# Two silus of a fused attention and feed-forward kernel written with tanh

### Which function is being tuned?

```python
xn = layernorm(x)
s = attention(xn)            # 16 heads, relative keys and values clipped to +-64, then Wo, bo
def ffn(x):                  # q(): FP4 quantise and dequantise, blocks of 16
    gate = q(x) @ q(w_gate).T
    y = q(x) @ q(w_up).T
    h = silu(gate) * y
    return q(h) @ q(w_down).T
out = x + s * silu(ffn(xn))
```

### Which lines change?

Both silus x / (1 + exp(-x)) become x/2 * (1 + tanh(x/2)). The halves are put into the gate and down weights as ScalarE copies them. ScalarE takes the tanh from PSUM, and one VectorE operation adds 1 and multiplies by the PSUM operand, writing the silu to SBUF. The exponentials, the copies of gate and output, the additions of 1, the reciprocals and the two GpSimd products go. `m_free` for gate and down is counted by VectorE. The up product moves from slot 9 to 10, its reader from 10 to 11, and the block maximum of the hidden rows from 14 to 12.

```diff
...
 
 LAG_EXP, LAG_T, LAG_EV, LAG_PV = 2, 4, 5, 10
 
-UNIT_JOBS = {"xq": 7, "gate": 8, "up": 9, "ht": 22, "down": 33, "pvt": 28, "at": 43, "wo": 47}
+UNIT_JOBS = {"xq": 7, "gate": 8, "up": 10, "ht": 22, "down": 33, "pvt": 28, "at": 43, "wo": 47}
 
 BATCH_JOBS = {"xn": 3, "q": 5, "v": 18, "k": 20}
 
...
         t_a, hq = f_g, f_e
         hqT = sb("hqT", [P, 3, P])
         ffn_e = sb("ffn_e", [P, P])
-        ffn_f = sb("ffn_f", [P, P])
-        ffn_gate = sb("ffn_gate", [P, P])
+        ffn_gate = sb("ffn_gate", [P, 2, P])
         pv_q = sb("pv_q", [P, NH, DK])
         rinv = sb("rinv", [P, NH])
         relT = sb("relT", [P, NH, GRP, DK])
...
 
         v_q = [sem("quant_x_vector_steps"), sem("quant_h_vector_steps")]
         g_q = [sem("quant_x_pool_steps"), sem("quant_h_pool_steps")]
-        v_f = sem("silu_reciprocals")
-        g_f = sem("silu_times_up")
-        v_o = sem("output_silu_reciprocals")
-        g_o = sem("output_gates")
+        a_tanh = sem("gate_tanh_ready")
+        a_otanh = sem("output_tanh_ready")
         a_pv = sem("pv_copied")
         v_rel = sem("rel_values_transposed")
         g_att = sem("attention_steps")
...
                 u = due(n, 6)
                 if u is not None:
                     finish_quant(0, u)
-                u = due(n, 13)
-                if u is not None:
-                    pool.wait_ge(v_f, 4 * u + 4)
-                    pool.wait_ge(m_free, JOB[("up", u)] + 1)
-                    pool.tensor_tensor(f_g[:, :], f_g[:, :], f_e[:, :], ALU.mult).then_inc(g_f, 1)
                 u = due(n, 16)
                 if u is not None:
                     quant_t(1, u, f_g[:, :])
                 u = due(n, 20)
                 if u is not None:
                     finish_quant(1, u)
-                u = due(n, 42)
-                if u is not None:
-
-                    pool.wait_ge(v_o, 2 * u + 2)
-                    if u:
-                        pool.wait_ge(g_end, 2 * u)
-                    pool.tensor_tensor(ffn_gate[:, :], ffn_f[:, :], ffn_e[:, :], ALU.mult).then_inc(g_o, 1)
                 v = due(n, 38)
                 if v is not None:
 
...
 
                     y = y_end[:, :]
                     pool.wait_ge(m_free, JOB[("wo", v)] + 1)
-                    pool.wait_ge(g_o, v + 1)
-                    pool.tensor_tensor(y, y, ffn_gate[:, :], ALU.mult).then_inc(g_end, 1)
+                    pool.wait_ge(m_free, JOB[("down", v)] + 1)
+                    pool.tensor_tensor(y, y, ffn_gate[:, v % 2, :], ALU.mult).then_inc(g_end, 1)
                     pool.wait_ge(g_end, 2 * v + 1)
                     pool.wait_ge(s_xe, 16 * (v + 1))
                     pool.tensor_tensor(y, y, x_end[:, :], ALU.add).then_inc(g_end, 1)
...
             def copy_weights(k):
                 job_full(act, "wffn", k)
                 if k < 2:
-                    act.activation(gate_up_w[:, k, :], p_m[:, 0:F], ACT.Copy).then_inc(m_free, 1)
+                    act.activation(gate_up_w[:, k, :], p_m[:, 0:F], ACT.Copy, scale=(0.5, 1.0)[k]).then_inc(m_free, 1)
                 else:
-                    act.activation(down_w[:, 0:2, :].rearrange("p a b -> p (a b)"), p_m[:, 0:2 * P], ACT.Copy)
-                    act.activation(down_w[0:96, 2, :], p_m[0:96, 2 * P:3 * P], ACT.Copy).then_inc(m_free, 1)
+                    act.activation(down_w[:, 0:2, :].rearrange("p a b -> p (a b)"), p_m[:, 0:2 * P], ACT.Copy, scale=0.5)
+                    act.activation(down_w[0:96, 2, :], p_m[0:96, 2 * P:3 * P], ACT.Copy, scale=0.5).then_inc(m_free, 1)
 
             for n in range(SLOTS):
 
...
                     job_full(act, "gate", u)
                     if u:
                         act.wait_ge(g_q[1], 3 * u)
-                    act.activation(f_e[:, :], p_m[:, 0:F], ACT.Exp, scale=-1.0)
-                    act.activation(f_g[:, :], p_m[:, 0:F], ACT.Copy).then_inc(m_free, 1)
+                    act.activation(f_e[:, :], p_m[:, 0:F], ACT.Tanh).then_inc(a_tanh, 1)
                 u = due(n, UNIT_JOBS["ht"] + 1)
                 if u is not None:
                     job_full(act, "ht", u)
...
                 if u is not None:
                     job_full(act, "down", u)
                     if u:
-                        act.wait_ge(g_o, u)
-                    act.activation(ffn_e[:, :], p_m[:, 0:P], ACT.Exp, scale=-1.0)
-                    act.activation(ffn_f[:, :], p_m[:, 0:P], ACT.Copy).then_inc(m_free, 1)
+                        act.wait_ge(m_free, JOB[("down", u - 1)] + 1)
+                    act.activation(ffn_e[:, :], p_m[:, 0:P], ACT.Tanh).then_inc(a_otanh, 1)
                 b = due_batch(n, BATCH_JOBS["xn"] + 1)
                 if b:
                     copy_xnT(b)
...
                 u = due(n, 17)
                 if u is not None:
                     quant_exponent(1, u)
-                u = due(n, 35)
-                if u is not None:
-                    dve.wait_ge(m_free, JOB[("down", u)] + 1)
-                    dve.tensor_scalar(ffn_e[:, :], ffn_e[:, :], 1.0, None, ALU.add).then_inc(v_o, 1)
+                u = due(n, UNIT_JOBS["down"] + 1)
+                if u is not None:
+                    dve.wait_ge(a_otanh, u + 1)
+                    if u >= 2:
+                        dve.wait_ge(g_end, 2 * (u - 2) + 1)
+                    dve.scalar_tensor_tensor(out=ffn_gate[:, u % 2, :], in0=ffn_e[:, :], scalar=1.0, in1=p_m[:, 0:P],
+                                             op0=ALU.add, op1=ALU.mult).then_inc(m_free, 1)
                 v = due(n, UNIT_JOBS["wo"] + 1)
                 if v is not None:
                     job_full(dve, "wo", v)
...
                 u = due(n, 1)
                 if u is not None:
                     quant_max(0, u, xn[:, u, :])
-                for i in range(3):
-                    u = due(n, 10 + i)
-                    if u is not None:
-
-                        dve.wait_ge(v_f, 4 * u + 1)
-                        third = f_e[:, i * F // 3:(i + 1) * F // 3]
-                        dve.reciprocal(third, third).then_inc(v_f, 1)
-                u = due(n, 10)
+                u = due(n, UNIT_JOBS["up"] + 1)
                 if u is not None:
                     job_full(dve, "up", u)
                     dve.tensor_tensor(f_g[:, :], f_g[:, :], p_m[:, 0:F], ALU.mult).then_inc(m_free, 1)
-                u = due(n, 14)
-                if u is not None:
-                    dve.wait_ge(g_f, u + 1)
+                u = due(n, 12)
+                if u is not None:
+                    dve.wait_ge(m_free, JOB[("up", u)] + 1)
                     quant_max(1, u, f_g[:, :])
                 u = due(n, 19)
                 if u is not None:
                     quant_round(1, u)
-                u = due(n, 39)
-                if u is not None:
-
-                    dve.wait_ge(v_o, 2 * u + 1)
-                    dve.reciprocal(ffn_e[:, :], ffn_e[:, :]).then_inc(v_o, 1)
                 v = due(n, RELV_END)
                 if v is not None:
 
...
 
                 u = due(n, 9)
                 if u is not None:
-                    dve.wait_ge(m_free, JOB[("gate", u)] + 1)
-                    dve.tensor_scalar(f_e[:, :], f_e[:, :], 1.0, None, ALU.add).then_inc(v_f, 1)
+                    dve.wait_ge(a_tanh, u + 1)
+                    if u:
+                        dve.wait_ge(g_q[1], 3 * u)
+                    dve.scalar_tensor_tensor(out=f_g[:, :], in0=f_e[:, :], scalar=1.0, in1=p_m[:, 0:F],
+                                             op0=ALU.add, op1=ALU.mult).then_inc(m_free, 1)
                 for e, tab in enumerate((rel_vl, rel_vr)):
                     if n == 13 + 2 * e:
 
```

### Where does the old version spend its time?

The page is one execution under the profiler, slowest core; times in us unless marked ns, Lnnn a source line. Parts: engine busy times, 40 slices in busy tenths (PEclk is TensorE's granted clock), DMA queues, the critical chain, the costliest instruction groups (busy, mean ns, idle before and its releaser), DMA issues.

```text
span 496.7 us, 16840 instructions
## 1 busy us (share of the span) xinstructions
PE 401.9 (81%) x6431; PEld 316.4 (64%) x6431; DVE 379.9 (76%) x999; ACT 377.8 (76%) x765; POOL 339.3 (68%) x432
## 2 busy tenths in 40 slices
PE   3413777998898996989799987988899999998884
PEld 1102555777677684777567775867767676777663
DVE  6798488797679697887679697976688787979742
ACT  2203897989789996889588987887698989888850
POOL 5464547568495968786766958786587868686454
PEclk9999999999899999999899999999799999999995
DMA  6586654367744453467743453668535353535200
GB/s 174 141 157 143 164 155 130 107 199 168 165 113 129 114 177 113 147 178 164 164 122 95 111 167 107 176 164 180 120 110 144 93 168 104 163 97 143 63 13 16
DMA packets 93197, 66.53 MB, mean 134 GB/s; under 512 B 4988, under 2 KB 92862, under 8 KB 93118
## 3 DMA queue, kind: packets, MB, share of 16 engines
q1 hardware_dynamic: 93118, 65.47, 49.9%
HBM read 42.25 MB, written 23.21 MB: 132 GB/s over the span
## 4 chain that ended last, share of the span: by engine, by line
PE 36%; ACT 21%; DMA 13%; issue 13%; POOL 8%; DVE 6%; SPq 3%; DVEq 0%; POOLq 0%; ACTq 0%
PE p_t L1111 10%; ACT pT L717 8%; PE p_pv L1213 8%; DMA d_skew<-d_rows 7%; ACT lrow L709 7%; PE p_rv L1236 4%; DMA win<-d_skew 4%; PE p_s L1185 4%; PE p_m L1275 2%; PE p_m L1288 2%; PE p_m L1111 2%; POOL d_rows L565 2%; DVE lrow L936 1%; ACT pv_sb L791 1%; PE p_m L1149 1%
## 5 line engine op out<-in xcount | busy, mean ns | idle before, releaser
L936 DVE CUSTOM_DVE_ANT_1 lrow<-p_s,win 128x512 f32<-128x512 f32 x240 | 161.2, 672 | 79.6 <-PE p_s L1185 72.3
L709 ACT ACTIVATE lrow<-lrow,mins 128x512 f32<-128x512 f32 x256 | 188.8, 738 | 2.2 <-DVE mins L936 2.2
L1111 PE MATMUL p_t<-ident,lrow 128*128 128x128 f32 x1024 | 159.5, 278 | 29.7 <-ACT pT L717 26.0
L717 ACT ACTIVATE pT<-p_t 128x512 f32<-128x512 f32 x256 | 156.0, 610 | 1.4 <-PE p_t L1111 1.4
L1111 PEld LDWEIGHTS p_t<-ident,lrow 128*128 128x128 f32 x1024 | 117.8, 142 | 57.8 <-issue 32.1
L1185 PE MATMUL p_s<-k_st,q_st 96*128 96x128 bf16 (+1 forms) x640 | 100.7, 256 | 9.2 <-DMA k_st<-d_parts 4.9
L565 POOL TENSOR_TENSOR d_rows<-d_rows,steps 128x512 f32<-128x512 f32 x64 | 82.1, 1283 | 5.0
L562 POOL TENSOR_TENSOR steps<-band,d_rows 128x512 f32<-128x512 f32 x64 | 69.2, 1081 | 11.5 <-ACT d_rows L725 11.4
L1213 PE MATMUL p_pv<-pT,vv 128*9 128x128 f32 x2048 | 69.8, 278 | 0.7 <-ACT pT L717 0.7
L1185 PEld LDWEIGHTS p_s<-k_st,q_st 96*128 96x128 bf16 x640 | 48.3, 98 | 25.3 <-issue 8.3
L1213 PEld LDWEIGHTS p_pv<-pT,vv 128*9 128x9 f32 x2048 | 50.3, 92 | 12.5 <-issue 10.9
(11 more groups left out here) (150 smaller groups left out, 664.9 us busy)
## 6 DMA issues: line engine op xcount, KB each, us to landing
d_skew<-d_rows SPq DMA_DIRECT2D x64, 256.0 KB, 3.3
win<-d_skew SPq DMA_DIRECT2D x32, 512.0 KB, 4.0
win<-d_skew SPq DMA_DIRECT2D x32, 384.0 KB, 3.5
d_parts<-qk_parts SPq DMA_DIRECT2D x12, 224.0 KB, 3.1
k_st<-d_parts SPq DMA_DIRECT2D x8, 336.0 KB
k_st<-d_parts SPq DMA_DIRECT2D x8, 224.0 KB
d_parts<-qk_parts SPq DMA_DIRECT2D x12, 128.0 KB, 3.9
q_st<-d_parts SPq DMA_DIRECT2D x16, 96.0 KB
```

Source lines behind the costliest of these rows:

```text
L709: act.activation(lrow[:, n % LRING, :], lrow[:, n % LRING, :], ACT.Exp, bias=mins[:, n % 8:n % 8 + 1], scale=-1.0).then_inc(a_p, 1)
L717: act.activation(pT[:, n % PRING, :, :].rearrange("p a b -> p (a b)"), p_t[n % 2][:, :], ACT.Copy)\
L936: dve.tensor_tensor_reduce(halves[0], halves[1], rel, -1.0, BIG, ALU.add, ALU.min, mins[:, n % 8:n % 8 + 1]).then_inc(v_l, 1)
L1111: return pe.transpose(dst, src, ident[0:rows, 0:rows])
```

### What were the times without the change?

| | before |
|---|---|
| median of 3 runs | 498.21 us (495.43 to 501.76) |
| the profiled execution | 499.59 us, span 496.7 us |
| TensorE matmul busy | 401.9 us, 81% of the span |
| VectorE busy | 379.9 us, 76% |
| ScalarE busy | 377.8 us, 76% |
| GpSimd busy | 339.3 us, 68% |
| VectorE idle ahead of its pass over the scores (L936) | 79.6 us |
| granted TensorE clock, mean | 0.974 |

### What was expected?

The prediction took TensorE, busy 81% of the span, to bound the loop. From 498 us it took 3 for VectorE and 7 for ScalarE, added 7 for the transpose's wait, got 495 and said 494 us, between 482 and 507.

### Faster or slower?

New time over old: 1.038, so slower.

The changed kernel took 513.7 us, median of 4 runs (512.77 to 515.66), beside 496.82 us before, median of 4 (491.76 to 501.76): a ratio of 1.038 (95% interval 1.0286 to 1.0474). It is slower. The ratio is not that of the medians: it compares the means of the fast runs, 513.96 and 495.13 us, and leaves out one run of the kernel before (501.76 us) as slow. The profiled execution took 514.48 us, its span is 512.8 us. The granted TensorE clock was 0.983 in it and 0.974 before, so the clock did not cause the loss.

What follows compares the result with a forecast made beforehand.

Steps and rivals of the forecast that it cites:

- The transpose will wait for VectorE's read of up: In slot 11 the attention-output transpose waits for VectorE's read of up: 0.9 us a tile, 14 in all, 7 us lost.
- The product's own move: The up product goes one slot later on TensorE; the sum gave this no cost beyond the wait for its read.
- ScalarE's shorter work gives 7 us, VectorE's 3 us: Dropped copies save ScalarE 0.43 us a tile on the path, 7 us; lighter VectorE work saves 0.2 us a tile, 3 us.
- most of VectorE's relief lies off the path: VectorE already sits idle some 80 us waiting for scores, so only 0.2 us a tile of its saving was counted.
- Slower if the hole stays whole and VectorE comes later still: At slot 11 TensorE's wait stays whole and VectorE comes later, about 1.5 us a tile; 10 us gained back: 512 us.
- Tanh and exp don't share a table: Smaller rival: on ScalarE, tanh and exp need four table loads of 1.28 us a tile, about 580 us; chance 2 in 100.

### Why was the prediction wrong?

The kernel went from 496.8 to 513.7 us by the medians (the ratio, 1.038, is that of the means, 495.1 and 514.0). The main cause is the move of the up product by one slot, from slot 9 to 10, with its reader on VectorE one slot later: the old kernel with that move alone, and its exponentials, copies and reciprocals kept, took 516.07 us, 1.0366 of before. The prediction said 494 us, within 482 to 507, and gave a kernel slower by over 2% 14 in 100.

*The transpose will wait for VectorE's read of up, 0.9 us a tile, and TensorE's other waits take half of that back: 7 us lost.* Right. All small products share one PSUM bank; VectorE reads up only behind its pass over the scores of slot 11, and TensorE waited 0.87 us in one tile, 12.3 us over 14 tiles. With the read put ahead of the pass the kernel took 506.7 us in place of 513.7, so the late read is worth 7 us by the medians and 9 by the ratios (1.038 and 1.0192). How much of the hole the other waits took back was not measured apart; 12.3 us of waiting cost 7 to 9.

*The product's own move was counted as free.* This is the first step that failed: the sum has no term for it. With the product left in slot 10 and only its read put early, so that the transpose no longer waits, the kernel still took 506.74 us beside 497.22, 1.0192 of before, 9.5 us that the sum lacks. Not all of it need be the product's place, since the silus have their new forms in that kernel; beside the kernel that keeps both tanhs but has up in slot 9 and gate freed by ScalarE (1.0026) 1.7 points are left, some 8 us. The traces show how: in slot 9 the 0.86 us product stood where TensorE otherwise has to wait for ScalarE; in slot 10 it comes behind the products with the values and relative values and pushes the scores of slot 11 and the transpose back, while most of the time that it used to fill stays empty: from the turn of slot 9 to that of slot 10 TensorE takes 1.45 us in place of 1.79, 0.34 us less for a product of 0.86, and waits 0.59 us there. TensorE's load wait for the exponentials rose from 21.8 to 34.5 us. And ScalarE, which takes its instructions in order, stands before the copy of the turned output meanwhile: that wait rose from 12.7 to 38.2 us, and the exponentials behind it start later (in one tile the copy starts at 459.36 us, the next exponential at 459.53).

The seven kernels, by ScalarE's wait for the turned attention output and by time:

| kernel | wait, us | ratio to before |
|---|---|---|
| before | 12.7 | 1 |
| up back at slot 9, gate freed by ScalarE | 13.1 | 1.0026 |
| old kernel, output silu alone by tanh | 13.5 | 1.0058 |
| up back at slot 9 | 20.3 | 1.0102 |
| up at slot 10, read ahead of the pass | 25.8 | 1.0192 |
| old kernel, up moved alone | 38.0 | 1.0366 |
| the change | 38.2 | 1.038 |

The order is the same in both columns, though the intervals of most neighbours overlap, so the table alone proves no step. Between the change and the kernel that reads up early the wait differs by 12.4 us, 0.78 us a tile, near the 0.87 us of the hole; from before to the one read early by 13.1 us, 0.82 us a tile, near the 0.86 us of the product.

*ScalarE's shorter work gives 7 us, VectorE's 3 us.* The second step that failed: no run shows a gain from them. With up back at slot 9 and gate freed by ScalarE, which keeps both tanhs and drops both silus' reciprocals, the kernel took 1.0026 (0.9992 to 1.006) of before. VectorE's saved time turned into waiting for scores (82.5 us before, 124.6 there, 145.7 in the change). That most of VectorE's relief lies off the path was right. In that kernel 0.27 us a tile of copying is gone from ScalarE, the copy of gate stays; with up at slot 9, dropping that copy too makes VectorE free the bank behind its pass, and the kernel took 1.0102, with 10.6 us of TensorE's loads waiting for that read. With up at slot 10 no such wait is left, and both copies are gone in the change; still it took 1.038 (1.0286 to 1.0474) beside 1.0366 (1.0313 to 1.0419) with the move alone, again no gain, though intervals this wide could hide some us. The output silu alone in the new form even lost a little, 1.0058 (1.0026 to 1.0091), so gate's form may have given back some of that; the two intervals overlap.

With these two steps mended the sum is 498 us, 7 for the late read, 9.5 for the product's place and no gain, 514.5 us; 513.7 was measured. That is no test, since both terms are differences of measured times that lead from the kernel before to the change. The move alone is one: it cost 18.9 us (516.07 beside 497.22), where the two terms make 16.5.

*Slower if the hole stays whole and VectorE comes later still, 1.5 us a tile, 10 us gained: 512 us.* Near the outcome in time, but by luck: the hole stayed (12.3 us), yet the 10 us gained were not seen, and the rest has another make-up. VectorE was not held up by its own work: it sat idle 3.19 us, and the scores for its pass came late, since they stood behind the up product.

*Tanh and exp don't share a table, 580 us.* It didn't come: two table loads in the whole execution, two before.

What stays open: what the output silu in its new form loses (1.0058). Four new waits of TensorE for its read, 4.2 us, are large enough, but they stand just so in the kernel that took 1.0026, and they weren't tested alone. Nor was the product's place: no run has up in slot 10 and read early with the silus as they were.

### What carries over to other kernels?

Where many small products go through one PSUM bank, the time at which a reader frees it is part of the schedule: before a read moves to another engine, look at what stands ahead of it in that engine's order and which product wants the bank next. An instruction moved by one slot has a price of its own, the wait it used to fill and the work it now pushes back, and this is to be read from the timeline of both slots. Time taken off an engine that already waits 80 us for its input comes back as more waiting; here 44 us less of VectorE work bought nothing that was seen.

### What did the runs show of the hardware?

The same VectorE product of 352 columns, one operand in PSUM, is listed with 461 ns where it follows a reciprocal (the kernel before, and with the output silu alone changed) and with 515 to 522 ns in the median in the other five, where it follows the read of the row minimum or an idle stretch. Part of it may be how two overlapping instructions are listed; no run here takes that apart.
